# Scoring VectorE's unit in another group, and a new order around the square roots

**Profiler page.** The page is one execution under the profiler, slowest core; times in us unless marked ns, Lnnn a source line. Parts: engine busy times, 40 slices in busy tenths (PEclk is TensorE's granted clock), DMA queues, the critical chain, the costliest instruction groups (busy, mean ns, idle before and its releaser), DMA issues.

```text
span 2852.3 us, 62924 instructions
## 1 busy us (share of the span) xinstructions
PE 2652.2 (93%) x27180; PEld 1087.3 (38%) x27180; DVE 2211.2 (78%) x4067; ACT 2000.1 (70%) x1545; POOL 179.2 (6%) x90
## 2 busy tenths in 40 slices
PE   6999888888887999999999999999999999999977
PEld 3555434343433333333333333333333333333336
DVE  4555667676767888888888888888888888888877
ACT  2222102020203999999999999999999999999951
POOL 2011103030303000000000000000000000000011
PEclk9999989898988999999999999999999999999999
DMA  3000103030305310211011112001111100000222
GB/s 121 30 30 30 44 8 103 31 105 28 100 19 105 76 20 19 47 37 19 11 25 23 33 19 46 15 11 20 32 37 34 18 17 15 11 11 17 97 80 74
DMA packets 101241, 115.37 MB, mean 40 GB/s; under 512 B 12553, under 2 KB 79379, under 8 KB 100883
## 3 DMA queue, kind: packets, MB, share of 16 engines
q1 hardware_dynamic: 99653, 110.21, 15.3%
q10 hardware_dynamic: 1302, 1.05, 0.1%
HBM read 68.78 MB, written 42.43 MB: 39 GB/s over the span
## 4 chain that ended last, share of the span: by engine, by line
PE 71%; ACT 15%; DVE 10%; issue 3%; DMA 0%; SPq 0%; DVEq 0%; ACTq 0%
PE ps L838 27%; PE ps L855 23%; ACT room L1115 13%; PE ps L627 7%; PE ps L771 6%; PE ps L700 2%; PE ps L608 2%; DVE room L1430 1%; ACT room L993 1%; PE ps L972 1%; PE ps L740 1%; DVE room L1226 1%; DVE ln_stats L1205 1%; DVE room L1270 1%; PE ps L782 1%
## 5 line engine op out<-in xcount | busy, mean ns | idle before, releaser
L1115 ACT ACTIVATE room<-ps 128x1536 f32<-128x1536 f32 x1280 | 1798.5, 1453 | 34.8 <-PE ps L838 6.8
L838 PE MATMUL ps<-room 99*32 99x512 bf16 x16384 | 1110.7, 380 | 27.2 <-DMA room<-shq 14.0
L855 PE MATMUL ps<-room 128*32 128x512 f32 x8192 | 1057.9, 592 | 1.0 <-ACT room L1115 1.0
L838 PEld LDWEIGHTS ps<-room 99*32 99x32 bf16 x16384 | 386.0, 95 | 998.4 <-ACT room L1115 567.4
L1493 DVE SCALAR_TENSOR_TENSOR room<-room 128x512 f32<-128x512 f32 x1024 | 708.5, 692 | 34.0
L993 ACT ACTIVATE room<-ps 128x1024 f32<-128x1024 f32 (+2 forms) x81 | 74.3, 932 | 561.6 <-PE ps L608 533.7
L627 PE MATMUL ps<-room 128*128 128x512 f32 x640 | 308.5, 639 | 37.1 <-DVE room L1366 17.4
L855 PEld LDWEIGHTS ps<-room 128*32 128x32 f32 x8192 | 246.3, 110 | 213.6 <-DVE room L1506 5.4
L1482 DVE TENSOR_SCALAR room<-ps 128x512 f32<-128x512 f32 x256 | 174.8, 683 | 195.3 <-PE ps L838 194.2
L771 PE MATMUL ps<-room 128*128 128x512 f32 x512 | 228.1, 603 | 6.6 <-DVE room L1415 6.6
L627 PEld LDWEIGHTS ps<-room 128*128 128x128 f32 x640 | 129.1, 206 | 200.6 <-issue 161.7
(11 more groups left out here) (138 smaller groups left out, 1317.8 us busy)
## 6 DMA issues: line engine op xcount, KB each, us to landing
room<-q_parts SPq DMA_DIRECT2D x192, 64.0 KB
room<-k_parts SPq DMA_DIRECT2D x24, 384.0 KB
room<-in_L_attn_x SPq DMA_DIRECT2D x16, 512.0 KB, 4.0
v_scratch<-room SPq DMA_DIRECT2D x8, 1024.0 KB, 5.1
room<-v_scratch SPq DMA_DIRECT2D x8, 1024.0 KB, 9.5
attn_scratch<-room SPq DMA_DIRECT2D x256, 32.0 KB, 1.7
room<-attn_scratch SPq DMA_DIRECT2D x16, 512.0 KB, 6.8
k_parts<-room SPq DMA_DIRECT2D x48, 128.0 KB, 3.8
```

The source lines that it names most:

```text
L838: mm = pe.matmul(ps[VW * c:VW * (c + 1), bank, :], k_sb[par][0:QKROWS, h, keys], q_sb[j][0:QKROWS, h, :], start=True, stop=True)
L855: mm = pe.matmul(ps[VW * h:VW * (h + 1), ACC, :], v_sb[par][:, t, h * VW:(h + 1) * VW], prob[:, place(t * GH + h), :], start=(t == 0), sto ...
L1115: act.activation(prob[:, ring:ring + SIZE, :], ps[:, bank:bank + SIZE, :], ACT.Exp, scale=DK ** -0.5).then_inc(exp_s, 1)
```

**Starting point.**

- median of three runs: 2850.93 us (2838.79 to 2851.46)
- profiled execution, its time / its span: 2854.07 us / 2852.3 us
- TensorE matmul busy: 2652.2 us, 93%
- VectorE / ScalarE / GpSimd busy: 2211.2 us, 78% / 2000.1 us, 70% / 179.2 us, 6%
- mean granted TensorE clock: 0.967
- chain that ended last: PE 71%, ACT 15%, DVE 10%, issue 3%
- within it: scores (L838) 27%, products (L855) 23%, exponentials (L1115) 13%
- VectorE's 9 operations on its unit, sum of their means: 5.68 us

**Reference program.**

```python
x = x + L0_attn(layernorm(x))    # keys, values, one AdamW step on W1, W2 from all tokens, then
                                 # h = q; for W, b in new_params: h = h + silu(h @ W + b)
x = x + L0_ffn(layernorm(x))     # softmax gate over 8 experts, threshold 0.1, dense experts
x = x + L1_attn(layernorm(x))    # 16 heads of 16, rope on q and k, softmax over all 4096 keys
x = x + L1_ffn(layernorm(x))     # x @ sign(weight).T
```

**Change tried.** In attention VectorE's unit of the next period is scored after the scores of the group with n % 5 == 2; before, the one of the next period was scored ahead of the scores of the group with n % 5 == 0. VectorE no longer takes the first step (`own_exponent`) of unit k + 1 before the rest of unit k, but does all steps of a unit in one go; the copy of a block's sums comes after a unit's steps and not between them. Before attention, the norms of the queries go straight into `shq` and their square roots are taken at the end, in two instructions, and no longer two in each iteration. The first layer of the next iteration's chunk 0 is computed ahead of chunk 1's norms, and the table for Sigmoid is loaded by hand after the gate's Exp.

```diff
         def own_read(k):
-            return 1 if k == 0 else (k - 1) * OWN_OPS + 2
+            return k * OWN_OPS + 1
         def own_done(k):
-            return (k + 1) * OWN_OPS + 1
+            return k * OWN_OPS + OWN_OPS
...
# TensorE, attention
-                        elif n % GP == 0:
-                            next_own(k + 1)
                         pe.wait_ge(exp_s, u * NGRP + (n - 1 + AHEAD))
                         scores(n, g % 2, j)
-                        if u == 0 and n == 0:
-                            next_own(1)
+                        if n % GP == 2:
+                            next_own(k + 1)
...
# ScalarE, second stage
+                if it == 0:
+                    gates(0, 1, 0)
+                gates(it, 1, 1)
+                for j in range(2):
+                    ready("zs1", j)
+                    gates(it, 2, j)
...
+                act.preload_act_table(ACT.Sigmoid if it < NC // 2 - 1 else ACT.Sqrt)
...
                 first_part(1, 0)
+                if it < NC // 2 - 1:
+                    gates(it + 1, 1, 0)
                 first_part(1, 1)
-                for j in range(2):
-                    ready("nq", j)
-                    act.activation(shq[:, bass.ds(it * (2 * CH) + j * CH, CH)], nq[j], ACT.Sqrt).then_inc(C["absq"], 1)
             act.wait_ge(km_n, 2 * NC)
+            act.wait_ge(C["nq"], NC)
             act.activation(kmax[:, 1:2], kmax[:, 0:1], ACT.Sqrt).then_inc(C["absq"], 1)
+            act.activation(shq[:, 0:CH], shq[:, 0:CH], ACT.Sqrt).then_inc(C["absq"], 1)
+            act.activation(shq[:, CH:T], shq[:, CH:T], ACT.Sqrt).then_inc(C["absq"], 1)
...
# VectorE, second stage
+                def first_layer(n, j):
+                    dve.wait_ge(cq_in[j], n * 16 + 16)
+                    silu(n, 1, j)
+                    dve.tensor_tensor(c_h[j], c_q[j], c_zs[j], ALU.add).then_inc(C["h1"], 1)
+                if it == 0:
+                    first_layer(0, 0)
+                first_layer(it, 1)
...
-                    dve.tensor_copy(nq[j], ps[0:H, 7, :]).then_inc(C["nq"], 1)
+                    dve.tensor_copy(shq[:, (it * 2 + j) * CH:(it * 2 + j + 1) * CH], ps[0:H, 7, :]).then_inc(C["nq"], 1)
...
                 values(1)
+                if it < NC // 2 - 1:
+                    first_layer(it + 1, 0)
                 norms(1)
...
# VectorE, attention
             def straight_attention():
-                own_exponent(0, 1)
-                last = NG * NC * NPER - 1
-                for k in range(last + 1):
+                for k in range(NG * NC * NPER):
                     u, p = divmod(k, NPER)
-                    if k < last:
-                        own_exponent((k + 1) % 2, k + 2)
-                    else:
-                        dve.wait_ge(own_step, own_done(k - 1))
-                        dve.sem_inc(own_step, 1)
-                    own_power(own_done(k) - 8, k % 2, k * GH - 1 if k >= 2 else None,
-                              (lambda: evacuate(u - 1)) if p == 0 and u else None)
+                    own_exponent(k % 2, k + 1)
+                    own_power(own_read(k), k % 2, k * GH - 1 if k >= 2 else None)
                     if p == 0 and u:
+                        evacuate(u - 1)
                         first_reciprocals(u - 1)
```

More of the change, by code:

```diff
@@ L187, in build @@
         lgT = wT
-        nq = two([CH], parts=H)
         used[0] = max(used[0], FIRST_GROUP)
@@ L456, in _ @@
             sp.wait_ge(C["nq"], NC)
-            sp.wait_ge(C["absq"], NC)
             def load_group(g, first):
@@ L861, in block_of_queries @@
                 pe.wait_ge(q_in[j], loaded)
-                steps = u * AGAIN_STEPS + 1
+                steps = u * AGAIN_STEPS
                 for n in range(NGRP):
@@ L872, in block_of_queries @@
                     if n % GP == 3 and k + 1 < NPER:
-                        pe.wait_ge(own_step, steps + again_read(k))
+                        pe.wait_ge(own_step, steps + own_read(k))
                         own_scores(k + 1, par, j)
@@ L880, in block_of_queries @@
                             if t % GH == GH - 1:
-                                pe.wait_ge(own_step, steps if t < 0 else steps + again_done(t // GH))
+                                pe.wait_ge(own_step, steps if t < 0 else steps + own_done(t // GH))
                             products(par, t % KT)
@@ L943, in attention @@
                             block_of_queries(it * 2 + (gg * NC + j), it * Q_IN + (gg * (NC // 2) + 1) * Q_IN, gg, par, j, after=True)
-                    last_products(gg, par, (gg + 1) * NC * AGAIN_STEPS + 1)
+                    last_products(gg, par, (gg + 1) * NC * AGAIN_STEPS)
             def exact_shift():
@@ L1052, in ready, with gates @@
                     act.wait_ge(C[name], it * 2 + (j + 1))
-                for layer, b in ((1, "01"), (2, "02")):
-                    for j in range(2):
[L1056 to L1061, removed]
+                def gates(n, layer, j):
+                    act.wait_ge(C[f"z{layer}"], n * 2 + (j + 1))
+                    for m in range(KH):
+                        i = act.activation(c_s[j][:, m, :], ps[:, 4 * (layer - 1) + 2 * j + m, :], ACT.Sigmoid, bias=col(f"0{layer}", m))
+                    i.then_inc(C[f"s{layer}"], 1)
+                if it == 0:
[4 more added lines that the diff above has]
+                    gates(it, 2, j)
                 for j in range(2):
@@ L1356, in chained, with silu @@
                     ready(name, j)
[L1359 to L1366, removed]
-                        else:
-                            dve.tensor_tensor(c_h[j], c_h[j], c_zs[j], ALU.add).then_inc(C["r"], 1)
+                def silu(n, layer, j):
+                    dve.wait_ge(C[f"s{layer}"], n * 2 + (j + 1))
+                    for m in range(KH):
+                        i = dve.scalar_tensor_tensor(c_zs[j][:, m, :], ps[:, 4 * (layer - 1) + 2 * j + m, :], col(f"0{layer}", m), c_s[j][:, m, :], ALU.add, ALU.mult)
+                    i.then_inc(C[f"zs{layer}"], 1)
+                    dve.wait_ge(C[f"zs{layer}"], n * 2 + (j + 1))
+                def first_layer(n, j):
[5 more added lines that the diff above has]
+                first_layer(it, 1)
+                for j in range(2):
+                    silu(it, 2, j)
+                    ready("h1", j)
+                    dve.tensor_tensor(c_h[j], c_h[j], c_zs[j], ALU.add).then_inc(C["r"], 1)
                 for j in range(2):
@@ L1466, in _ @@
                 values(1)
+                if it < NC // 2 - 1:
+                    first_layer(it + 1, 0)
                 norms(1)
-            dve.wait_ge(C["absq"], NC + 1)
+            dve.wait_ge(C["absq"], 1)
             dve.tensor_scalar(kmax[:, 2:3], kmax[:, 1:2], -SLACK, None, ALU.mult).then_inc(km_n, 1)
             dve.wait_ge(km_n, 2 * NC + 1)
+            dve.wait_ge(C["absq"], 2)
             dve.tensor_scalar(shq[:, 0:CH], shq[:, 0:CH], kmax[:, 2:3], None, ALU.mult).then_inc(shift_s, 1)
+            dve.wait_ge(C["absq"], 3)
             dve.tensor_scalar(shq[:, CH:T], shq[:, CH:T], kmax[:, 2:3], None, ALU.mult).then_inc(shift_s, 1)
@@ L1482, in own_exponent, with own_power @@
                 dve.tensor_scalar(own_z[i], ps[:, OWN, :], LOG2E_4, -126.0, ALU.mult, ALU.max).then_inc(own_step, 1)
-            def own_power(step, i, free, between=None):
+            def own_power(step, i, free):
+                dve.wait_ge(own_step, step)
                 dve.tensor_scalar(own_t[i], own_z[i], ROUND, None, ALU.add).then_inc(own_step, 1)
@@ L1494, in own_power @@
                     src = own_m
-                    if n == 1 and between:
-                        between()
                 if free is not None:
@@ L1551, in attention @@
                     u = b + NG * NC
-                    own_exponent(0, u * NPER + 1)
                     for k in range(NPER):
-                        if k + 1 < NPER:
-                            own_exponent((k + 1) % 2, u * NPER + (k + 2))
-                        own_power(u * AGAIN_STEPS + (1 + again_done(k) - 8), k % 2, u * KT + (k * GH - 1))
+                        own_exponent(k % 2, u * NPER + (k + 1))
+                        own_power(u * AGAIN_STEPS + own_read(k), k % 2, u * KT + (k * GH - 1))
                     evacuate(u)
```

**Outcome.** Change in run time: -2.4%.

The changed kernel takes 2781.58 us (median of four runs, 2777.49 to 2782.44) where the kernel before takes 2851.19 us: 0.976 of it, interval 0.973 to 0.979.

A forecast was written before the change was run, and what follows sets the result against it. The prediction took ScalarE to bound attention, TensorE close behind. It summed 20 us from attention and 16 us from the borders to 36 us off 2851, so 2815 us, range 2798 to 2837 us.

The forecast's parts named there:

- ScalarE is the limit, with 1.405 us for an exponential, so 0.08 us of a period can be won: Attention: five exponentials cost 7.03 us of the 7.13 us period; 0.08 us less in each of 256 periods, 20 us.
- TensorE has 6.9 us of work in a period, so it has little room: Attention: 64 scoring matmuls and 32 of products take TensorE 6.9 us a period, close behind ScalarE.
- In a group with products TensorE falls behind and the next scores come late; in the group without products it waits: Attention: VectorE's unit (0.22 us) delays scores in a group with products; moved behind the other group's scores, it fills a wait.
- VectorE's chain is done in time, over 2 us before its product asks: Attention: VectorE's chain takes 5.7 us, done over 2 us early even with the first reciprocals and the copy of sums.
- the danger that the prediction had named with 2 us a block: Attention: without the early exponent TensorE waits for VectorE's chain some 2 us in 32 blocks; 2879 us, slower 0.04.
- At each of three borders of the second stage 5 to 6 us less, 16 in all: Stage ahead of attention: next first layer before the norms, no table loads between; 5 to 6 us less a border, 16 in all.
- The large square root: End of the stage ahead of attention: costs under 1 us on the path, as the first 512 columns go first.

**Why the prediction missed.**

**The main cause.** A period of attention is 16 units of scores: five groups of three, 0 to 4, for ScalarE and one unit for VectorE; there are 256 periods. TensorE may score a group only when the exponential of the group two before it is done. Before the change TensorE waited 0.22 us in each period for one of the five exponentials, since between the scores of group 1 and those of group 3 it had 1.51 us of other work (one set of scores, one of products) and 1.73 us pass until the exponential of group 1 is done. The change puts VectorE's unit, 0.22 us of scoring, right into this wait. The period went from 7.13 to 6.92 us, attention from 1826.7 to 1773.0 us. With the unit put at any of three other places, the rest of the change kept, the kernel took 2834 to 2871 us in place of 2782.

**"ScalarE is the limit, with 1.405 us for an exponential, so 0.08 us of a period can be won."** This is the step that failed. The price was the busy time of all exponentials divided by their count. But the record of one lasts 1453 ns and overlaps with the next one where that can start early; where it starts late, the same overlap hides part of the wait. So that quotient holds waits, and it fell to 1.374 us with the change. The first two exponentials of the changed kernel, whose scores both lay ready, started 1.33 us apart, and with the unit ahead of group 2's scores five in a row took 6.86 us, so at most 1.35 us from one start to the next. Five then take 6.67 to 6.75 us by estimate, and not 7.03. With each exponential of the kernel before 80 ns shorter (the last 32 of 512 queries left out), the kernel took 17 us less, the price of one exponential in a period and not of five; and the same cut of the changed kernel gave nothing. Before the change ScalarE was 98% busy between 1050 and 2700 us, and its rate was not the limit.

The Trainium skill, page ScalarE: Activation LUTs, section What ACT_TABLE_LOAD costs, says what would have warned of this: an ACTIVATE with immediate operands takes 186 ns + 0.833 ns a column, and neighbours overlap by about 93 ns. For 1536 columns that is an estimate of 1466 ns, and 1373 ns back to back; the traces have 1453 to 1457 ns for one and, in the pair, 1.33 us from start to start, so a little more overlap. The slope agrees with the 80 to 86 ns that 96 columns took off. The Trainium skill, page Perfetto Trace Analysis, section Identifying the Most-Contended Engine, advises to judge ScalarE by its occupancy; in this case the measurement decides against that, as at 98% occupancy five exponentials shorter by 80 ns each gave 17 us and not the 54 us that a limit there would have given.

**"TensorE has 6.9 us of work in a period, so it has little room."** The work was right, and this was the number to predict from: 64 scoring matmuls at 16 in 0.86 us and 32 of products at 8 in 0.86 us are 6.9 us, and 6.92 us is what the period became. The distance from 7.13 to 6.92 us, 0.21 us in 256 periods, is the 54 us measured; the prediction took 0.08 us and so 20 us. These 34 us are the miss: 36 us were forecast, and the medians lie 70 us apart.

**"In a group with products TensorE falls behind and the next scores come late; in the group without products it waits."** The wait in that group was rightly named. But to stand directly ahead of a group's scores is not what does the harm: with the unit behind the scores of group 3, with products following it, the kernel took 2838 us. What counts is which windows, from the end of a group's scores to the start of those two groups later, hold the unit. There are two short ones, from group 1 to 3 and from group 2 to 4, each with 1.51 us of other work. With the unit ahead of group 2's scores, the first is filled and the second is not, and the kernel took 2834 us. Behind group 2's scores it is in both, and there the kernel took 2782 us.

**"VectorE's chain is done in time, over 2 us before its product asks."** It held in this kernel: between 1000 and 2500 us the list of waits has none of TensorE for VectorE. In the block whose reciprocals begin at 1512.51 us the latest chain ends at 1528.38 us, and the products that need it begin at 1530.97 us, 2.6 us later. But it depends on the place. With VectorE's new order and the unit scored where it was before, VectorE came late to the unit's bank after a block's reciprocals, ScalarE idled 1.1 us a block, and the kernel took 2871 us. This is close to the danger that the prediction had named with 2 us a block, but TensorE waited there for VectorE to read the unit's bank, and not ahead of a product; the new place avoids it.

**"At each of three borders of the second stage 5 to 6 us less, 16 in all."** The mechanism is right and the size near: in the traces an iteration took 143.0 to 143.3 us before and 136.6 us now, 6.3 to 6.8 us less a border and 19.8 us in all. By the medians it is less, 13 us with the unit behind the scores of group 3 and attention at its old pace, and 70 - 54 = 16 us in the changed kernel. The runs of the kernel before spread over 18 us, so the size is known no better than that. The timeline of a border after shows the sigmoids (L1046) with no table load ahead of them, and the second layer's matmuls waiting 1.38 us, where they had waited 5.55 us and then run at half pace (granted clock 0.50 from 773.0 to 777.5 us before, 1.00 from 755 to 759 us now):

```profile
750.50 1.26 ACT L1046 ACTIVATE room<-ps,bcol 128x512 f32<-128x512 f32 x2 [5.49 <-PE ps L617]
...
751.86 1.41 DVE L1359 SCALAR_TENSOR_TENSOR room<-ps,bcol,room 128x512 f32<-128x512 f32 x2 [0.42 <-ACT room L1046]
...
755.27 3.70 PE L617 MATMUL ps<-room 128*128 128x512 f32 x8 [1.38 <-DVE room L1367]
```

The eight matmuls take 3.70 us there. Before, the first of the border took 1.22 us and the next five 0.86 us each, and only then 0.43 us each. What the loads, the early layer and the pace are worth apart was not measured. The large square root takes 3.17 us, and no cost of it shows: ScalarE still waits 2.94 us for the first scores after it, and from the last activations of the second stage to the first exponential it is 20.3 us before and after.

**What to carry to other kernels.**

As this case shows, a busy share near 100% on an engine whose records overlap need not name the limit. Follow the chain of waits for one period, see how many of the engine's instructions are in it, and take the distance to the sum of the other engine's work as what can be won. Where two engines hand work back and forth over a ring of two buffers, list what the first one does between filling a buffer and filling it again. Here the windows with the least work set the pace, and a small piece of work was free only where it lay in both of them at once. A rearrangement of this kind also shifts the deadline of the third engine, so check its longest stretch (here the reciprocals) against the new place.

**What the runs showed of the hardware.**

Two exponentials of 1.45 us started 1.33 us apart (2.79 us for both). Two matmuls on two 32-column strips ahead of a group's scores delayed its exponential as much as four on four strips: 1.09 us from the first matmul to the exponential in both cases, 0.88 us with none ahead. The Trainium skill, page TensorEngine Tiling (Array Packing), section Key Properties, says that different tiles of the array work in parallel; by that, halving the number of strips saves no time, and the trace agrees.
